# Auxiliary PSUM work in four one-bank tiles of half the size, and exponentials issued two steps ahead

### What is the reference?

```python
# x is (8, 4096, 1024), 16 heads of 64; all of it for each batch element
Q, K = rope(x @ Wq + bq, x @ Wk + bk)
V = x @ Wv + bv
scores = Q @ K.T                             # per head, causal
attn = softmax(scores / sqrt(64))
y = layernorm(x + (attn @ V) @ Wo + bo)
# a mixture of experts, 8 experts and top 2 of them, on its own 2048 tokens,
# which are rows of the same tensor:
gate_up = y[tokens] @ gate_up_proj[e] + gate_up_bias[e]
glu = (clip(up) + 1) * gate * sigmoid(1.702 * gate)
down = (glu @ down_proj[e] + down_bias[e]) * topk_weight
out = layernorm(y + scatter_add(down))
```

### Which lines change?

The two AUX tiles of 1,024 columns become four of 512, so the PSUM space stays the same. Units of two 512-column halves become two units (K, Q, Q2, O, P, B, T); S1 takes one head in place of two and M likewise; V, G and D keep their size, with both 256-column halves in one tile. The matmuls of long units are dealt out in four parts over the slots, and in the side blocks too the long and the light units are spread each by themselves. A unit takes the free tile that has been free the longest. In main slots ScalarE issues its exponentials two steps ahead, before it evacuates the slot's units. V is evacuated by one instruction in place of two. The down bias of the experts, added by 32 GpSimd instructions over 1,024 columns, becomes four small matmuls (N) with four additions on VectorE. Loads of inputs and weights are issued in smaller or later pieces, and those at the start wait for earlier ones. Queries of the side blocks go from ST straight to QP, without a pass through DRAM.

```diff
-    PARTS = {"K": 2, "Q": 2, "Q2": 1, "V": 1, "B": 2, "O": 2, "P": 2, "G": 1, "D": 1, "T": 1, "S1": 1, "M": 1}
+    PARTS = {"K": 4, "Q": 4, "Q2": 2, "V": 4, "B": 4, "O": 4, "P": 4, "G": 4, "D": 4, "T": 1, "N": 1, "S1": 1, "M": 1}
+    LIGHT = ("S1", "T", "N", "M")
...
         if n < 16:
-            out = ([Unit("Q2", n // 4)] if n % 4 == 0 else []) + [Unit("K", n)]
+            out = (halves("Q2", n // 4) if n % 4 == 0 else []) + halves("K", n)
         else:
-            out = [Unit("K", n), Unit("Q", n)]
+            out = halves("K", n) + halves("Q", n)
         return out + [Unit("V", n, 0), Unit("V", n, 1)]
...
         j = qchunk(s)
-        return [Unit("S1", s, p, qt, c) for p in range(2) for qt in range(4) for c in range(j + 1)]
...
-                        items.append((share, 1 if x.kind == "T" else 4, (x, p, parts)))
-                        if p < parts - 1 and short and short[0][0] < share + (0.15 if s > 3 else 0.0):
...
-                            items.append((share, 1, (short.pop(0)[1], 0, 1)))
+                        items.append((share, 1, (x, p, parts)))
                 else:
                     share, x = short.pop(0)
                     items.append((share, 1, (x, 0, 1)))
             at = [[] for _ in range(n)]
-            for kind in (True, False) if s > 3 else (None,):
-                mine = [y for y in items if kind is None or (y[2][0].kind in ("S1", "T")) == kind]
+            for kind in (True, False):
+                mine = [y for y in items if kind is None or (y[2][0].kind in Unit.LIGHT) == kind]
                 total, sofar = sum(c for _, c, _ in mine), 0
                 for share, c, x in mine:
                     k = int((n - 1) * (sofar + 0.5 * c) / total)
+                    if s < 4 and kind:
+                        k = int(share * n)
...
-                at[3].append((Unit("M", s, 1), 0, 1))
+                for h in (2, 3):
...
+                for h in range(2):
+                    last = max([i for i in range(n) for x, _, _ in at[i] if (x.kind, x.a, x.b) == ("S1", nxt, h)] + [0])
+                    assert last < n - 4
+                    at[min(n - 4, last + 3)].append((Unit("M", nxt, h), 0, 1))
...
-        held, last, flip = [None, None], [None, None], 0
+        held, last = [None] * 4, [None] * 4
         for k, (_, parts) in enumerate(self.slots):
             for x, p, n in parts:
                 if p == 0:
-                    x.bank = 1 - flip if held[1 - flip] is None else flip
-                    assert held[x.bank] is None
-                    x.slot0, x.prev, flip = k, last[x.bank], x.bank
+                    free = [b for b in range(4) if held[b] is None]
+                    x.bank = min(free, key=lambda b: (last[b].u if last[b] is not None else -1, b))
+                    x.slot0, x.prev = k, last[x.bank]
                     held[x.bank] = last[x.bank] = x
                 if p == n - 1:
...
+
+
 def pairs_or_heads(s):
...
-    AUX = [es.enter_context(nc.psum_tensor(f"AUX{i}", [128, 1024], F32)) for i in range(2)]
+    AUX = [es.enter_context(nc.psum_tensor(f"AUX{i}", [128, 512], F32)) for i in range(4)]
...
     def pe_maxima(e, x):
-        s, p, qt, c = x.a, x.b, x.c, x.d
...
         cols = s1_cols(x)
         masked = c >= 2 * qt if s < 4 else c == qchunk(s)
-        for hh in range(2):
-            h = 2 * p + hh
-            i = e.matmul(aux[:, 512 * hh:512 * hh + cols],
-                         qp[:, qbuf(s), h, 128 * qt:128 * (qt + 1)], kp[:, n % NSLOT, h, 0:cols],
-                         start=True, stop=not masked)
-            if masked and s < 4:
-                i = e.matmul(aux[:, 512 * hh:512 * (hh + 1)], IDENT[:, :],
-                             MASKS[:, 512 * (c - 2 * qt):512 * (c - 2 * qt + 1)], start=False, stop=True)
-            elif masked:
-                i = e.matmul(aux[:, 512 * hh + cols - 128:512 * hh + cols], IDENT[:, :], MASKD[:, :],
-                             start=False, stop=True)
+        i = e.matmul(aux[:, 0:cols], qp[:, qbuf(s), h, 128 * qt:128 * (qt + 1)], kp[:, n % NSLOT, h, 0:cols],
+                     start=True, stop=not masked)
+        if masked and s < 4:
+            i = e.matmul(aux[:, :], IDENT[:, :], MASKS[:, 512 * (c - 2 * qt):512 * (c - 2 * qt + 1)],
+                         start=False, stop=True)
+        elif masked:
+            i = e.matmul(aux[:, cols - 128:cols], IDENT[:, :], MASKD[:, :], start=False, stop=True)
         i.then_inc(s_u, 1)
     def pe_turn(e, x):
...
+        if x.kind == "N":
+
+            e.wait_ge(s_ct, 5)
+            e.wait_ge(s_dnb, 16)
+            e.matmul(aux[:, :], SG[0:8, 128 * x.a:128 * (x.a + 1)],
+                     XN[2][0:8, 512 * x.b:512 * (x.b + 1)], start=True, stop=True).then_inc(s_u, 1)
             return
...
-        for half in range(2):
+        if x.kind in ("V", "G", "D"):
+            for half in range(2):
+                for k in range(8):
+                    if (8 * half + k) * parts // 16 != part:
+                        continue
+                    dst = aux[:, 256 * half:256 * (half + 1)]
+                    if x.kind == "V":
...
+                if k * parts // 8 != part:
                     continue
                 if x.kind in ("K", "Q", "Q2"):
                     wi, nq = (x.a, 256) if x.kind == "Q2" else (wi_of(x.a), 512)
...
     def dve_max(e, x):
-        s, p, qt, c = x.a, x.b, x.c, x.d
-        aux = AUX[x.bank]
+        s, h, qt, c = x.a, x.b, x.c, x.d
         e.wait_ge(s_u, x.u + 1)
         m = mbuf(s)
-        cols = s1_cols(x)
-        e.tensor_reduce(mx[:, m, 2 * p:2 * p + 2, qt, c],
-                        aux[:, :].rearrange("p (b n) -> p b n", b=2)[:, :, 0:cols],
-                        axis=AX.X, op=ALU.max).then_inc(s_mx, 1)
-        if od.maxdone[(s, p)] is x:
+        e.tensor_reduce(mx[:, m, h, qt, c:c + 1], AUX[x.bank][:, 0:s1_cols(x)], axis=AX.X, op=ALU.max).then_inc(s_mx, 1)
...
+    def dve_bias_rows(e, x):
+
+        a = ACC[:, 1024 * x.a + 512 * x.b:1024 * x.a + 512 * (x.b + 1)]
+        e.wait_ge(s_u, x.u + 1)
+        e.wait_ge(s_hb, 2)
+        e.tensor_tensor(a, AUX[x.bank][:, :], a, ALU.add).then_inc(s_dm, 1)
...
-            s, p = x.a, x.b
+            s, h = x.a, x.b
             nq = 256 if s < 4 else 512
             e.wait_ge(s_u, x.u + 1)
-            e.activation(qp[64:65, qbuf(s), 2 * p:2 * p + 2, 0:nq],
-                         aux[64:65, :].rearrange("p (h c) -> p h c", h=2)[:, :, 0:nq], AF.Copy).then_inc(s_row, 1)
+            e.activation(qp[64:65, qbuf(s), h, 0:nq], aux[64:65, 0:nq], AF.Copy).then_inc(s_row, 1)
         elif x.rope >= 0:
             nq = 256 if x.kind == "Q2" else 512
             g = x.a if x.kind == "Q2" else wi_of(x.a) % 4
             col = (0 if x.kind == "K" else 8) + 2 * g
             e.wait_ge(s_u, x.u + 1)
-            if x.rope > 1:
+            if x.rope > 1 and x.b == 0:
                 e.wait_ge(s_rope, 3 * x.rope - 4)
-            for half in range(2):
-                e.activation(EOS[x.rope % 2][:, nq * half:nq * (half + 1)], aux[:, 512 * half:512 * half + nq], AF.Identity,
-                             bias=BKQ[:, col + half:col + half + 1]).then_inc(s_eo, 1)
+            e.activation(EOS[x.rope % 2][:, nq * x.b:nq * (x.b + 1)], aux[:, 0:nq], AF.Identity,
+                         bias=BKQ[:, col + x.b:col + x.b + 1]).then_inc(s_eo, 1)
...
-            for kk in range(2):
-                dst = vp[:, n % NSLOT, 2 * half + kk, :].rearrange("p (g t c) -> p g t c", g=2, c=64)[:, :, 0:3:2, :]
-                e.activation(dst, aux[:, 512 * kk:512 * kk + 256].rearrange("p (g t c) -> p g t c", g=2, c=64),
-                             AF.Copy).then_inc(s_va, 1)
+            dst = VP[:, 1536 * (n % NSLOT) + 768 * half:1536 * (n % NSLOT) + 768 * (half + 1)]
+            e.activation(dst.rearrange("p (g t c) -> p g t c", g=4, c=64)[:, :, 0:3:2, :],
+                         aux[:, :].rearrange("p (g t c) -> p g t c", g=4, c=64), AF.Copy).then_inc(s_va, 1)
...
-                while ahead <= od.ahead(k, 1):
+                while ahead <= od.ahead(k, 1 if od.slots[k][0] < side_steps else 2):
                     act_exp(e, ahead)
                     ahead += 1
...
-    def pool_dnb(e, ex, u):
-
-        row = XN[ex % 2]
-        a = ACC[:, 1024 * u:1024 * (u + 1)]
-        if ex + u == 0:
-            e.wait_ge(s_hb, 2)
-            e.wait_ge(s_cf, 5)
-        else:
-            e.wait_ge(s_dm, 2 * ex + u)
-        e.wait_ge(s_dnb[ex % 2], 16 * (ex // 2 + 1))
-        e.tensor_scalar(XN[2][:, :], row[:, :], COEF[:, 16 + 8 * u + ex:17 + 8 * u + ex], None,
-                        ALU.mult).then_inc(s_dt, 1)
-        e.wait_ge(s_dt, 2 * ex + u + 1)
-        e.tensor_tensor(a, XN[2][:, :], a, ALU.add).then_inc(s_dm, 1)
...
+        def half_x0(i, h):
+            e.dma_start(X0[i][:, 2048 * h:2048 * (h + 1)], io["x0T"][i][:, 2048 * h:2048 * (h + 1)]).then_inc(s_xs[i], 16)
+
         e.dma_start(WK[0][:, :], io["wk"][0]).then_inc(s_wk[0], 16)
```

(121 more changed lines are left out.)

278 lines of the change are left out of this document (145 added, 133 removed).

### What does the profiler show before the change?

The page is one execution under the profiler, slowest core; times in us unless marked ns, Lnnn a source line. Parts: engine busy times, 40 slices in busy tenths (PEclk is TensorE's granted clock), DMA queues, the critical chain, the costliest instruction groups (busy, mean ns, idle before and its releaser), DMA issues.

```text
span 3026.9 us, 50385 instructions; the slowest of 8 cores (3000.9 to 3026.9 us)
## 1 busy us (share of the span) xinstructions
PE 2449.4 (81%) x14135; PEld 1252.4 (41%) x14400; DVE 1781.4 (59%) x2004; ACT 1744.2 (58%) x3551; POOL 894.0 (30%) x635
## 2 busy tenths in 40 slices
PE   3887777758888888988988889888887677788876
PEld 1554433324444454444444444444444333333332
DVE  3331354646666566766766666566554777877833
ACT  1343324646666666766666666666666456666666
POOL 1444644394223243132222341322322111000101
PEclk8998989989999999999999999999999899999998
DMA  8346644322232243322323333233322222111122
GB/s 150 87 84 134 160 107 110 64 67 52 62 64 62 62 101 73 76 37 57 70 57 72 83 70 67 39 64 66 62 51 64 65 84 77 65 67 60 37 79 77
DMA packets 99788, 225.82 MB, mean 75 GB/s; under 512 B 12068, under 2 KB 62020, under 8 KB 93636
## 3 DMA queue, kind: packets, MB, share of 16 engines
q0 software_dynamic: 19440, 80.22, 16.9%
q1 hardware_dynamic: 80084, 142.34, 15.0%
HBM read 246.24 MB, written 44.06 MB: 96 GB/s over the span
## 4 chain that ended last, share of the span: by engine, by line
PE 56%; DVE 17%; issue 9%; ACT 6%; DMA 5%; POOL 4%; SPq 1%; DVEq 0%; ACTq 0%; another core or an unknown queue 0%; POOLq 0%
DVE MX L757 12%; PE AUX L520 11%; PE CTX L706 10%; PE S L680 10%; PE AUX L613 8%; PE AUX L618 4%; PE AUX L635 4%; PE AUX L640 3%; ACT P L1052 3%; DMA TAB<-tab 2%; PE AUX L646 2%; POOL XN L1188 1%; ACT EO L1001 1%; DMA q_d<-ST 1%; PE AUX L537 1%
## 5 line engine op out<-in xcount | busy, mean ns | idle before, releaser
L757 DVE TENSOR_REDUCE MX<-AUX 128x2 bf16<-128x1024 f32 (+3 forms) x1200 | 1346.6, 1142 | 796.1 <-PE AUX L520 522.1
L1052 ACT ACTIVATE P<-S 128x512 bf16<-128x512 f32 (+3 forms) x2304 | 1172.8, 562 | 426.6 <-PE S L680 261.1
L520 PE MATMUL AUX<-KP,QP 128*128 128x512 bf16 (+3 forms) x2319 | 682.3, 365 | 291.7 <-DVE MX L757 120.1
L706 PE MATMUL CTX<-P,VP 128*128 128x512 bf16 (+3 forms) x2224 | 807.3, 364 | 122.7 <-ACT P L1052 82.3
L680 PE MATMUL S<-QP,KP 128*128 128x512 bf16 (+3 forms) x2250 | 810.5, 365 | 9.5 <-ACT P L1052 2.9
L520 PEld LDWEIGHTS AUX<-KP,QP 128*128 128x128 bf16 x2400 | 210.1, 98 | 589.6 <-issue 459.3
L706 PEld LDWEIGHTS CTX<-P,VP 128*128 128x128 bf16 x2304 | 225.5, 98 | 451.1 <-issue 285.6
L804 POOL TENSOR_TENSOR ST<-EO,TAB 128x1024 bf16<-128x1024 bf16 x76 | 161.0, 2119 | 726.0 <-ACT EO L1001 682.1
L680 PEld LDWEIGHTS S<-QP,KP 128*128 128x128 bf16 x2304 | 226.1, 98 | 162.8 <-issue 6.8
L1001 ACT ACTIVATE EO<-AUX,CF 128x512 bf16<-128x512 f32 (+1 forms) x168 | 104.5, 673 | 245.0 <-PE AUX L613 230.7
L613 PE MATMUL AUX<-XT,WK 128*128 128x512 bf16 x618 | 160.6, 404 | 29.6 <-DMA XT<-x0T 23.3
(11 more groups left out here) (126 smaller groups left out, 2340.4 us busy)
## 6 DMA issues: line engine op xcount, KB each, us to landing
FW<-gu POOLq DMA_DIRECT2D x64, 512.0 KB, 6.2
XT<-xbf_d SPq DMA_DIRECT2D x24, 1024.0 KB, 6.2
TAB<-tab SPq DMA_DIRECT2D x48, 384.0 KB, 6.7
FW<-dn POOLq DMA_DIRECT2D x32, 512.0 KB, 6.2
KP<-ST SPq DMA_DIRECT2D x192, 64.0 KB, 3.3
XN<-x SPq DMA_DIRECT2D x20, 512.0 KB, 5.2
out<-XN SPq DMA_DIRECT2D x20, 512.0 KB, 2.9
QP<-q_d SPq DMA_DIRECT2D x32, 260.0 KB
```

The lines of the kernel that those rows point to most:

```text
L520: i = e.matmul(aux[:, 512 * hh:512 * hh + cols], qp[:, qbuf(s), h, 128 * qt:128 * (qt + 1)], kp[:, n % NSLOT, h, 0:cols], start=True, stop ...
L706: e.matmul(CTX[:, c0:nq], vp[:, n % NSLOT, kt % 4, VO[h]:VO[h] + 128], P[t % 3][:, c0:nq], start=first, stop=last).then_inc(s_pv, 1)
L757: e.tensor_reduce(mx[:, m, 2 * p:2 * p + 2, qt, c], aux[:, :].rearrange("p (b n) -> p b n", b=2)[:, :, 0:cols], axis=AX.X, op=ALU.max).the ...
L1052: e.activation(P[t % 3][:, c0:nq], S2[sbank(t)][:, c0:nq], AF.Exp, scale=0.125).then_inc(s_exp, 1)
```

### How fast was the old version?

| | us |
|---|---|
| time, median of three runs | 3019.81 |
| lowest of the three | 3018.91 |
| profiled execution, its own time | 3028.39 |
| span of the profiled core (slowest of eight, 3000.9 to 3026.9) | 3026.9 |
| TensorE busy | 2449.4 (81%) |
| VectorE busy | 1781.4 (59%) |
| ScalarE busy | 1744.2 (58%) |
| GpSimd busy | 894.0 (30%) |
| mean granted TensorE clock, share of full, by core | 0.964 to 0.974 |

### What happened to the run time?

New time over old: 0.9015, so faster.

The time fell from 3020.44 us to 2723.03 us (medians), which is 297.4 us less; the ratio is 0.9015, with a 95% interval of 0.8995 to 0.9036.

A forecast was written before the change was run, and what follows sets the result against it. The prediction took TensorE to set the pace, with short waits for unread PSUM tiles as most of its idle time. 180 + 40 + 28 + 10 - 70 = 188 us less gave about 2832, predicted as 2835 us, range 2755 to 2920.

The forecast's parts named there:

- Tile waits: TensorE's waits in the main part for PSUM tiles not yet read: 180 of an estimated 300 us expected back with four tiles.
- 70 us for new waits: Taken off the gain: VectorE's longer queue, already busy 236 of 300 us from 2500 to 2800 us, would hold TensorE.
- the fear: From 2500 to 2800 us VectorE is already busy for 236 of 300 us, so its queue will hold TensorE there.
- TensorE's busy time: TensorE, busy 2449.4 us of the span: the matmul work was to stay, with no gain counted.
- the forecast of an unchanged average: The granted clock, 0.97 on average, should stay.
- Exponentials two steps ahead: Exponentials issued a step earlier should return 40 of the 117 us of context waits.
- The wait for the experts' gate: One single TensorE wait of 28.0 us, expected to go with the GpSimd bias work.
- Start and loads: The start of the kernel should give 10 us.
- The rival that was feared: Longer VectorE queue delays context copies and evacuations; all 190 us added lie on the path: about 3020 us; within 2%: 0.07.
- The dealing in equal parts: Long work comes to TensorE in equal parts; named beside the four tiles within the 180 us, without its own size.

### Why was the prediction wrong?

**The cause of the gain.** The kernel went from 3020.4 to 2723.0 us because TensorE has four independent tiles to fill in place of two, so that it seldom comes to one that VectorE or ScalarE has not read: its waits for tiles fell from 311 to 103 us. With the long units in one piece again and four tiles the kernel took 2765.4 us; with only two of the four tiles in use, and all else the same, 3229.7 us. The waits behind the maxima were 114.1 us with four and 358.8 us with two. Two tiles of the new size hold half of what the two tiles of before held, so this pair changes the space with the number. The halved units with four such tiles fill the same space as before, and took 254 us less than the kernel before; 28 of these are one wait that went with another part of the change (below). The dealing of long units in equal parts adds 43 us. The other parts (V in one evacuation, the loads, the queries) were in both kernels of the pair and were not run alone. A kernel with four tiles but the units of before, two tiles each, was not tried either, so how much of the gain needs the halved units is open. The prediction had named this mechanism and this path, and they held; it had the sizes wrong.

The Trainium skill, page "Perfetto Trace Analysis", section Matmuls, says that independent groups of matmuls should rotate through different PSUM banks so that the reading of one overlaps the matmuls of the next. The traces agree, and add that two tiles were not enough here: VectorE takes 0.69 us to reduce what one matmul, recorded for 0.38 us, has written.

**Tile waits: forecast 110 us net, measured 208.** This is the step that failed most. The prediction took 180 of an estimated 300 us as returned, which is 60%, and then took off 70 us for new waits behind VectorE's longer work. The waits for tiles, without a single one of 28 us, fell from 311 us (189.5 behind the maxima, 69.7 behind K and Q, 52 behind other readers) to 103 us (92.6, 0.5 and 10). That is 67% back with VectorE's load already in it, so it is the 70 us that had nothing behind them; without them the forecast would have been about 2762 us, inside its range. The long stretch in the middle shows it: VectorE went from 62% to 75% busy there, and TensorE's waits behind the maxima still fell, from 83.3 to 26.4 us. With four tiles a queue of units waiting to be reduced costs nothing until TensorE comes to a tile that is still in it; a higher load alone is no wait. Only in the last stretch, which holds the 300 us that the fear came from, was it borne out in part, as a gain that did not come: VectorE was 68% busy before and 73% after, waits behind the maxima stayed at 42.6 and 40.6 us, and the stretch gave 24.4 us of the 305.8.

**TensorE's busy time: forecast unchanged, measured 63 us less.** The prediction added up waits alone. In a run of 512-column matmuls one starts every 0.215 us and each is recorded for 0.38 us, so every time TensorE stops, 0.165 us of the last one's end stands alone and counts as busy. TensorE stopped 335 times and not 624: 289 stops at 0.165 us are, as an estimate, 48 us of the 63. The Trainium skill, page "TensorE: Matmul & The Clock Gate", section Single matmul latency, puts the constant part of a matmul's latency at 166 ns at full clock. The records of this trace have the same, 165 ns, but their ends are modelled and not measured, so this is no test of it. The rest comes from the clock. On the profiled core the mean granted clock rose from 0.964 to 0.971 of full speed, which on 2449 us of busy time is about 18 us, an estimate again. Part of that is the stop of 28 us: while it lasted the granted clock fell to 0.50 of full, the level of 1.2 GHz, and the first 512-column matmuls behind it were recorded for 0.63 us and not 0.38. Two stretches of the kernel before, during the stop and behind it, with the granted clock third from the end:

```profile
662.00:684.00 22.00, 0.04 (x1) 0.07 (x2) 1.06 (x3) 0.43 (x2) 20.49 (x12) 0.50 0.33 68
684.00:688.00 4.00, 4.00 (x15) 1.88 (x16) 2.65 (x4) 3.13 (x7) 3.85 (x2) 0.50 0.30 61
```

Over all cores the forecast of an unchanged average held (0.964 to 0.974 before, 0.967 to 0.973 after).

**Exponentials two steps ahead: forecast 40 us of gain, measured 13 us of loss.** With one step ahead, and all else as in the kernel after, the time was 2709.4 us; the kernel before with two steps took 1.0035 times its time. The context matmul's waits for exponentials did fall from 82.3 to 42.2 us, but 26 of these 40 us came without the second step (55.9 us with one). What the prediction had missed is that ScalarE's reciprocal of a head's sum now stood behind one more exponential, and that VectorE waits for it with its whole queue: 100.9 us of idle time in 96 stops, against 42.2 in 54. With that normalisation one slot later, for heads of 12 or more steps, the stop fell to 39.6 us and the kernel took 2695.6 us. What the second step is worth once the stop is gone was not run. The waits for the context copy, which the prediction had counted with the gain, rose from 35.6 to 52.0 us.

**The wait for the experts' gate: forecast 28 us, and it went.** GpSimd's 32 instructions for the down bias had stood in its queue at the first gate: it began its part of that gate (FT<-FT) 680.1 us into the span, 56 us after VectorE had started on its operand (FT<-AUX) at 624.0. These are the two groups in the kernel before, with the start of their first instruction:

```profile
L846 DVE TENSOR_SCALAR FT<-AUX,CF x64: 465/475/477, 624.0 to 2208.3; 128x256 bf16<-128x256 f32 x64
L850 POOL TENSOR_SCALAR FT<-FT x64: 1056/1061/1586, 680.1 to 2212.0; 128x256 bf16<-128x256 bf16 x64
```

With the bias as four matmuls no such wait is left.

**Start and loads: forecast 10 us of gain, without a reason given, measured 19 us of loss.** DMA waits went from 68 to 87 us, 61 to 72 in the first stretch. Keys that had not landed cost more (15.6 to 28.2 us), and so did context rows in the last stretch (7.4 to 15.7); two waits for inputs and query weights are new (10.0 us together), while those for queries fell (18.1 to 8.7). Why the keys and the context rows cost more is not shown; it would fit that TensorE came to them sooner. No run has the loads of before with the rest of the change, so what the loads in pieces are worth is open.

**The sum.** 110 + 40 + 28 + 10 = 188 us were forecast. The traces show 208 of tile waits, 24 of context waits (40.1 back for exponentials, 16.4 lost for copies), 28 for the gate, -19 for DMA and 63 of busy time: 304 of the 305.8 us between the two spans. Two terms came out 98 and 63 us above the forecast, and two came out 16 and 29 us below it. These partly cancel, and leave an error of 116 us.

**The rival that was feared, the added reduction time on the path,** did not come about. The forecast of 190 us was near by recorded durations (178 us more), but the records of reductions overlap, and VectorE worked only 107.7 us more in all (1781.4 to 1889.1), while its idle time ahead of the reductions fell from 796.1 to 447.0 us. Its share of 69% was forecast as 67%; with the prediction's own numbers it would have been 70% of the shorter time.

**The dealing in equal parts** had been taken as part of the gain without a size. It is worth 43 us with four tiles (2765.4 us without it, 2722.7 with it). Done alone on the two tiles of before, it made the kernel over 220 us slower (3253.9 us). The trace fits a long unit holding half of all tiles for longer: the waits behind the readers of long units rose, behind K and Q from 69.7 to 86.1 us and behind the experts' from 31.6 to 94.1.

### What carries over to other kernels?

Where one engine fills PSUM tiles of uneven kinds and others empty them, count the tiles that can fill independently before the bytes: here the same space in four pieces, with units of half the size, brought most of the 254 us that the kernel gained without the finer order. Spread long units finely only when enough tiles are left for the short ones meanwhile. Before work is moved to the front of an in-order engine, look at what stands behind it there and who waits for that with a queue of its own: here moving the consumer a slot later gave 27 us.

### What did the runs show of the hardware that was not expected?

The fixed part of a reduction from PSUM is as large as the part for 128 columns. Its record is 285 ns for 128 columns, 419 for 256, 556 for 384 and 688 for 512, which is about 134 ns for each 128 columns and 150 ns whatever the width.

```profile
L779 DVE TENSOR_REDUCE MX<-AUX 128x1 bf16<-128x384 f32 x128 | 71.1, 556 | 25.4 <-PE AUX L538 24.7 <-issue 0.3
L779 DVE TENSOR_REDUCE MX<-AUX 128x1 bf16<-128x256 f32 x128 | 53.5, 419 | 24.0 <-PE AUX L538 23.5
L779 DVE TENSOR_REDUCE MX<-AUX 128x1 bf16<-128x128 f32 x128 | 36.5, 285 | 27.7 <-PE AUX L538 27.5
```

Before, the shapes of 256, 512, 768 and 1,024 columns took 426, 696, 959 and 1227 ns, also some 134 ns for each 128. So the halving cost only its extra fixed parts, and less than their 150 ns each: the records of successive reductions overlap, and 1,200 more of them added 110 us of busy time.
